# Other places for the W_fc tiles, and quantising behind the gelu, in the first fc stage

### What is the reference?

```python
# x: (16, 2048, 1024); W_r, W_i: (1024, 1024); W_fc: (4096, 1024); W_proj: (1024, 4096)
def absmean(W):
    gamma = mean(abs(W)) + 1e-6
    return sign(W / gamma) * minimum(round(abs(W / gamma)), 1.0)      # -1, 0, 1
def attn(x):
    r, i = sigmoid(x @ W_r.T), sigmoid(x @ W_i.T)
    log_a = 8.0 * r * log_sigmoid(lambd)
    a, b = exp(log_a), sqrt(maximum(1 - exp(2 * log_a), 0)) * (i * x)
    return h     # h[t] = a[t] * h[t-1] + b[t] along the sequence
def ffn(x):
    h = gelu(x @ absmean(W_fc).T, approximate=False)
    h = layernorm(h, ln_w, ln_b)
    return h @ absmean(W_proj).T
x = x + attn(layernorm(x))
x = x + ffn(layernorm(x))
```

### What was edited?

`FC_PLACE` puts more of the tiles that are quantised early into P places (the last of them is tile 14 instead of 19) and the first three X tiles later (15, 18 and 19 instead of 7, 10 and 14). Six tiles instead of four are quantised ahead of step 0. In a step the gelu, the square and the scaling are queued first; then come the clamps of the tiles that the step before had begun, the scaled copies of new ones, and W_proj's sums. Tile indices reach 31 in step 16 instead of 18. The sums start at step 3 instead of 5 and go on until 29 instead of 28, and ScalarE's are held back in steps 19 to 21 instead of 20. Supertile 1's statistics run one step later (`late=9`). `quant_a`, `quant_b`, `wp_load` and `wp_abs_next` are as they were.

```diff
@@ -173,8 +173,8 @@
             wcast[(key, e)] = p.dma(dst[:, e * D:(e + 1) * D], src[e, :, :], f"d_w{key}{e}", "gpsimd")
 
 
-    FC_PLACE = ("F0 G0 Q0 P0 F1 P1 P2 X0 F2 P3 X1 G1 F3 P4 X2 P5 "
-                "F4 G2 P6 P7 F5 X3 L0 G3 F6 L1 R0 G4 F7 G5 G6 G7").split()
+    FC_PLACE = ("F0 G0 Q0 P0 F1 P1 P2 P3 F2 P4 P5 G1 F3 P6 P7 X0 "
+                "F4 G2 X1 X2 F5 X3 L0 G3 F6 L1 R0 G4 F7 G5 G6 G7").split()
     fc_tile = {}
     p.wait("sync", wcast[("i", 1)])
     for h in range(NH):
@@ -507,7 +507,7 @@
 
     ln_first = {}
 
-    def feed(k, ln1_next, before_gelu=None, late=0):
+    def feed(k, ln1_next, after_gelu=None, late=0):
 
         prep1 = {}
         rows1 = None
@@ -518,12 +518,12 @@
             fc_group(k, h)
             if h >= 4 and h % 4 == 0:
                 stat3(k, h // 4 - 1)
-            if before_gelu:
-                before_gelu(h)
             gelu(k, h)
             gsquare(k, h)
             if h >= 4:
                 gscale(k, h - 4)
+            if after_gelu:
+                after_gelu(h)
             if ln1_next is not None:
                 n = h - late
                 if n in (2, 4, 6, 8):
@@ -758,10 +758,13 @@
 
     fc_a = {}
 
-    def fc_quant(h):
+    fc_open = []
+
+    def fc_quant_a(h):
         eng = "vector" if h % 4 == 3 else "scalar"
         z = FC_PLACE[h]
-        fc_a[z], wfc_ready[h] = quant(eng, place(z), fc_tile[h], tok_inv_fc, 0, wfc_q[:, h * D:(h + 1) * D], [])
+        sl, fc_a[z] = quant_a(eng, place(z), fc_tile[h], tok_inv_fc, 0)
+        fc_open.append((h, sl, fc_a[z]))
         if z[0] == "X":
             p.wait("sync", fc_a[z])
             load_x_pair(1, 2 * int(z[1]))
@@ -769,19 +772,25 @@
             p_done[int(z[1])] = fc_a[z]
             wp_load()
 
-    fc_next = 4
+    def fc_quant_b():
+        while fc_open:
+            h, sl, ta = fc_open.pop(0)
+            wfc_ready[h] = quant_b(sl, ta, wfc_q[:, h * D:(h + 1) * D], [])
+
+    fc_next = 6
 
     def feed0_gelu(h):
         nonlocal fc_next
-        while fc_next < min(NH, 4 + -(-3 * (h + 1) // 2)):
-            fc_quant(fc_next)
+        fc_quant_b()
+        while fc_next < min(NH, 6 + -(-3 * (h + 1) // 2)):
+            fc_quant_a(fc_next)
             fc_next += 1
-        if h % 4 == 0:
-            p.wait("scalar", fc_a[f"G{h // 4}"])
+        if h % 4 == 3 and h < NH - 1:
+            p.wait("scalar", fc_a[f"G{(h + 1) // 4}"])
         if h == 16:
             ln_first[(1, 0)] = [fc_a["L0"]]
             ln_first[(1, 1)] = [fc_a["L1"]]
-        while wp_n < NH and wp_n in wp_in_order() and h >= 5 + 0.72 * wp_n and not (h == 20 and wp_n % 4 != 3):
+        while wp_n in wp_in_order() and h >= 3 + 0.82 * wp_n and not (h in (19, 20, 21) and wp_n % 4 != 3):
             wp_abs_next(h)
         if h == 30:
             p.wait("tensor", *[wp_abs[i] for i, s in wp_seq])
@@ -872,10 +881,13 @@
         for i in (4 * n + 3, 4 * n, 4 * n + 1, 4 * n + 2):
             wp_quant_b(i)
 
-    for h in range(4):
-        fc_quant(h)
+    for h in range(6):
+        fc_quant_a(h)
+        if h % 2:
+            fc_quant_b()
     gsq_first[:] = [fc_a["Q0"]]
-    feed(0, 1, before_gelu=feed0_gelu, late=8)
+    p.wait("scalar", fc_a["G0"])
+    feed(0, 1, after_gelu=feed0_gelu, late=9)
     assert wp_n == NH and fc_next == NH
     slot_read["A0"] = slot_read["A1"] = [fc_tok[(0, NH - 1)]]
     weights_step(0)
```

### What did one profiled run look like?

One profiled execution on the slowest core, in us unless ns is written; L12 is line 12 of the kernel. 1 busy time (PEld: TensorE's weight loads), 2 busy tenths in 40 slices (PEclk: granted clock), 3 DMA queues, 4 the chain that ended last, 5 costly groups with the idle time before them and its releaser, 6 DMA issues.

```text
span 1352.8 us, 18484 instructions; the slowest of 8 cores (1345.7 to 1352.8 us)
## 1 busy us (share of the span) xinstructions
PE 1237.1 (91%) x6144; PEld 525.1 (39%) x6264; DVE 842.5 (62%) x1522; ACT 755.3 (56%) x1166; POOL 23.7 (2%) x44
## 2 busy tenths in 40 slices
PE   2744777989999999999999999999999999999998
PEld 0212223444444444444444444444444434444443
DVE  3687767876557737666557836676557835676333
ACT  3687797853558363864458363864468273851320
POOL 2000001200000000000000000000000000000000
PEclk8876889999999999999999999999999999999999
DMA  9962774522000210012000210012000210000001
GB/s 179 291 214 92 226 242 160 171 94 76 1 1 25 62 40 1 8 48 71 0 1 24 63 40 0 9 47 71 1 1 24 72 30 1 9 31 24 1 24 39
DMA packets 32783, 85.14 MB, mean 63 GB/s; under 512 B 4016, under 2 KB 4016, under 8 KB 32688
## 3 DMA queue, kind: packets, MB, share of 16 engines
q1 hardware_dynamic: 26928, 67.16, 15.8%
q0 software_dynamic: 5760, 16.78, 4.8%
HBM read 71.34 MB, written 16.78 MB: 65 GB/s over the span
## 4 chain that ended last, share of the span: by engine, by line
PE 72%; ACT 11%; issue 6%; DVE 6%; DMA 5%; SPq 0%; DVEq 0%; ACTq 0%; POOL 0%; POOLq 0%
PE yp L566 30%; PE gp L443 25%; PE gp L324 12%; PE pS L470 2%; DMA wp_f<-wfc 2%; DMA wp_f<-wp 1%; PE pS L260 1%; ACT g_f L453 1%; ACT gp L336 1%; ACT qi L638 1%; ACT gp L342 1%; DMA wi_q<-wi 1%; PE pS L242 1%; PE yp L242 1%; ACT t_a L346 1%
## 5 line engine op out<-in xcount | busy, mean ns | idle before, releaser
L443 PE MATMUL gp<-ln,wfc_f 128*128 128x512 bf16 x1996 | 459.9, 384 | 7.3 <-DVE wfc_f L644 3.0
L566 PE MATMUL yp<-g_f,wp_f 128*128 128x512 bf16 x2004 | 451.2, 379 | 3.5 <-DVE tmp L582 1.0
L453 ACT ACTIVATE g_f<-gp 128x512 bf16<-128x512 f32 x256 | 151.9, 597 | 341.7 <-PE gp L443 336.9
L443 PEld LDWEIGHTS gp<-ln,wfc_f 128*128 128x128 fp8e4 x2048 | 196.2, 99 | 267.6 <-issue 49.4
L566 PEld LDWEIGHTS yp<-g_f,wp_f 128*128 128x128 fp8e4 x2048 | 198.1, 98 | 252.3 <-issue 17.8
L459 DVE TENSOR_TENSOR gsq_f<-g_f 128x512 bf16<-128x512 bf16 x256 | 108.7, 425 | 233.7 <-ACT g_f L453 217.1
L324 PE MATMUL gp<-ln,wr_q 128*128 128x512 bf16 x498 | 125.2, 389 | 19.8 <-DVE ln L308 12.1
L324 PE MATMUL gp<-ln,wi_q 128*128 128x512 bf16 x502 | 123.9, 388 | 7.2 <-DVE t_q L367 6.7
L487 DVE TENSOR_SCALAR g_f<-g_f,lnw_pp 128x512 bf16<-128x512 bf16 x256 | 86.9, 347 | 18.5 <-PE pS L470 18.5
L336 ACT ACTIVATE gp<-gp 128x1024 f32<-128x1024 f32 x64 | 64.4, 1007 | 41.2 <-PE gp L324 41.2
L324 PEld LDWEIGHTS gp<-ln,wr_q 128*128 128x128 bf16 x512 | 48.6, 99 | 88.3 <-issue 37.2
(11 more groups left out here) (153 smaller groups left out, 1062.1 us busy)
## 6 DMA issues: line engine op xcount, KB each, us to landing
wp_f<-wp SPq DMA_DIRECT2D x32, 512.0 KB, 6.3
y<-xb SPq DMA_DIRECT2D x64, 256.0 KB, 2.2
xb<-x SPq DMA_DIRECT2D x48, 256.0 KB, 3.2
ln<-wp POOLq DMA_DIRECT2D x10, 512.0 KB, 5.1
wp_f<-wp POOLq DMA_DIRECT2D x9, 512.0 KB, 6.0
xb<-x SPq DMA_DIRECT2D x8, 512.0 KB, 7.0
wfc_f<-wfc SPq DMA_DIRECT2D x8, 512.0 KB, 20.4
g_f<-wfc SPq DMA_DIRECT2D x8, 512.0 KB, 18.1
```

Source lines behind the costliest of these rows:

```text
L443: fn = lambda E, d=d: E.matmul(bank(h % 4), wfc_q[:, h * D + d * 128:h * D + (d + 1) * 128], ch(ln[k % 2], d), start=(d == 0), stop=(d == ...
L453: gelu_tok[(k, h)] = p.op("scalar", lambda E: E.activation(ch(g_sb, h), bank(h % 4), AF.Gelu))
L566: fn = lambda E, kh=kh: E.matmul(pY[b][:, :], wp_q[:, (d * NH + kh) * 128:(d * NH + kh + 1) * 128], ch(g_sb, kh), start=(kh == 0), stop=(k ...
```

### How long did it take before?

| what | value |
|---|---|
| time, median of 3 runs | 1354.14 us (1353.8 to 1479.46) |
| profiled execution, its own time | 1354.36 us |
| span of the profiled core (4) | 1352.8 us; cores 1345.7 to 1352.8 us |
| PE / DVE / ACT busy over the span | 91% / 62% / 56% |
| the stage of the change | from 117.48 us (first tile quantised) to 212.6 us (last gelu's end) |
| granted TensorE clock, 120 to 160 / 160 to 200 / 320 to 360 us | 0.84 / 0.88 / 1.00 |

### Did it help?

About level: a run takes 0.33% more time than it did.

The kernel got slower: 1358.71 us in the median of 7 runs, against 1354.03 us. The ratio is 1.0033, with a 95% interval of 1.0024 to 1.0043. In some executions the cores of one die show a lower granted clock and take longer; the medians here are over all executions, and the ratios leave out those of 1394 us and more. The forecast was 1347.3 us, with a range of 1341.5 to 1353.5.

What follows compares the result with a forecast made beforehand. ScalarE was taken to end last in the first supertile's first fc stage, so gains come only from its idle time: 5.8 + 2 - 1 = 6.8 us, from 1354.1 to 1347.3 us, between 1341.5 and 1353.5.

Steps and rivals of the forecast that it cites:

- 5.8 us less for W_proj: First fc stage of the first supertile: ScalarE's 5.8 us of waits for W_proj tiles not yet landed go almost wholly.
- nothing for VectorE: Same stage: ScalarE's two waits of 1.6 us for a tile VectorE quantised (under G1 and G3) stay.
- 2 us less for TensorE: Same stage: of ScalarE's 7.7 us of waits for TensorE, some 2 us go, as sums lie more evenly over the last steps.
- 1 us more for x: Same stage: 1 us is taken off the gain for x tiles that now load later.
- the way to the other side: x's second and third pair load behind five or more W_proj tiles; ScalarE stalls longer than 5.8 us, at 1357 us.

### Why was the prediction wrong?

The main cause of the slowdown is the first x pair, which loads too late. The new places moved its tile from 7 to 15 and the W_proj tiles ahead of it, so on the profiled core its load is issued at 141.4 us behind eleven W_proj loads, and lands after ScalarE has begun to wait for it. ScalarE stands still for 3.1 us in the mean of the cores, and TensorE, which has the statistics of that x ahead of the next fc group, waits behind it. With that one tile put two places ahead, the square's wait was gone, the ratio to the kernel before fell from 1.0033 (1.0024 to 1.0043) to 1.0008 (0.9998 to 1.0018), and the stage fell from 97.9 to 94.6 us; before the change it took 93.6. The Trainium skill, "DMA: Bandwidth & Descriptors", section "Queues, rings and completion order", says that each SDMA engine consumes the descriptors of a ring in order. The trace agrees: the pair landed after all eleven W_proj tiles asked for ahead of it, and took 10.4 us from issue to landing in the mean of the cores; asked for behind six tiles, with at most one of them still on its way, it took 4.1 us.

The forecast added up ScalarE's idle time: 5.8 us less for W_proj, nothing for VectorE, 2 us less for TensorE, 1 us more for x, so 6.8 us less in all. Measured, in the mean of the cores, it was 5.85 us less for W_proj, 2.5 us more for VectorE, 3.6 us more for TensorE, 3.1 us more for x and 0.5 us more for a variance row, so 3.8 us more in all, and the stage got 4.3 us longer. Step by step:

- The 5.8 us of waits for W_proj were to go almost wholly, and to come off the time. They went, 5.85 us to 0. That these microseconds would come off the time was the step that failed: with the x load brought forward, ScalarE's idle time in the stage is 16.6 us, against 16.3 us before the change. W_proj's 5.85 us are replaced by 3.2 us for TensorE, 2.5 us for VectorE and 0.5 us for the variance row. So the change without its late load gains nothing that can be measured. The smaller of the two W_proj waits before the change, 1.5 us in the mean, stood ahead of gelu 9. On the profiled core it was 1.3 us and worth next to nothing, since the matmuls of that gelu had only just ended when the sum behind the tile was done. TensorE's timeline there, before the change, read from 142 to 146 us:

```profile
142.50 3.80 PE L443 MATMUL gp<-ln,wfc_f 128*128 128x512 bf16 x9
```

  Nine matmuls reach to 146.3 us, so the eighth, the last of gelu 9's, ends at about 146.0 (an estimate), and the gelu began at 146.09. After the change the same gelu waits 2.4 us in the mean of the cores, now for TensorE. The larger wait, 4.35 us in the mean, stood ahead of gelu 11 and hid nothing. ScalarE's and TensorE's timelines before the change, core 4:

```profile
155.10 1.06 ACT L615 ACTIVATE wp_f<-wp_f 128x1024 f32<-128x1024 f32 x1 [4.51 <-DMA wp_f<-wp]
```

```profile
148.73 3.63 PE L443 MATMUL gp<-ln,wfc_f 128*128 128x512 bf16 x16
```

  These sixteen matmuls are those of gelus 11 and 12, and they end at 152.4 us, while gelu 11 begins only at 156.16. That gain was real where it stood: with the x load brought forward, gelu 11 begins 2.3 us earlier in the stage than before the change. It was lost again by gelu 19, which begins 0.9 us later than before: in that kernel ScalarE waits 3.1 us for VectorE ahead of gelu 12, where it had waited 1.6 us, and 2.5 us for TensorE ahead of gelus 13 to 19, where it had not waited.
- The two waits for VectorE were to stay. They grew from 3.2 to 5.7 us. I had named the postponed clamps that VectorE now does ahead of the tile that ScalarE needs, but priced them at nothing. Their worth is less than their length: with both tiles quantised by ScalarE a step earlier, 5 us of waits went, the stage got 2.1 us shorter, and the waits for TensorE grew by 2.5 us.
- For x tiles that load later I took off 1 us. ScalarE waited 3.1 us, and the stage got 3.4 us shorter without it. I looked at the second and third pair, three steps ahead of their use, and named a stall there as the way to the other side, at 1357 us. The mechanism was that one; the pair was the first, asked for in step 6 and needed in step 9 behind eleven loads.
- TensorE was to be waited for 2 us less, as the sums lie more evenly. The waits ahead of gelus 29 to 31 did fall from 4.5 to 2.3 us, but the waits for TensorE in all rose from 6.8 to 10.4 us, at gelus 9 and 19 above all (2.4 and 1.7 us, next to none before). Nor are the sums a gain in themselves: by the conditions in the code, the changed kernel has queued 20 sums ahead of gelu 22 and the one before 24, of about 1.05 us each on ScalarE. With the x load brought forward it is 1.6 us ahead there and 1.0 us behind at gelu 31. Spreading the four sums of step 22 over two steps left the time at 1354.82 us, against 1354.58.
- The range held 1341.5 to 1353.5 us, and the change came out 5.2 us above it: the terms for VectorE, x and TensorE were each too low, and together they outweighed W_proj's.

Was it the order, gelu first? Not by itself, as far as the runs show. With the old order and the four tiles ahead put back and the new places kept, the kernel took 1357.1, 1357.1 and 1361.0 us, ratio 1.0039 (1.0023 to 1.0055), but there x was asked for behind twelve W_proj tiles and ScalarE waited 5.1 us for it; the old order with an early x load was not run. What the order does to the statistics is seen apart from that: with x brought forward and the quantising queued behind supertile 1's squares as well, the stage took 91.4 us instead of 94.6. Of that, 1.6 us were lost after the stage, 1.3 of them in a wait of ScalarE's for the mean of W_proj's absolute values, which that order also puts off. The ratio to before, 1.0004 (0.9982 to 1.0027), doesn't tell it from the kernel before; nine of its ten executions took 1351.6 to 1354.0 us, so a gain of about a microsecond is possible but not shown.

### What carries over to other kernels?

When loads share one queue, emptying places earlier does not only bring those loads forward: it puts them ahead of everything that is asked for later, so look for the load with the least slack behind them. Before a wait is counted as a gain, look at what the other engine was doing at its end; here, on the profiled core, the matmuls of the next gelu ended within about a tenth of a microsecond of the work that had waited 1.3 us. Where the wait hides nothing, as with the one of 4.5 us, look further down: the gain can be lost again to waits that the same change makes longer. An operand that another engine needs in the same step can be made by the engine that needs it, or a step earlier; that was worth 2.1 us of the stage while x came late, and nothing measurable (94.4 against 94.6 us) once x was early.

### What did the runs show of the hardware?

A wait of TensorE's cost more here than its own length. After the change TensorE was idle from 139.3 to 143 us, for squares that VectorE had not done. The windows of that kernel (columns as in the windows shown first, the granted clock third from the end):

```profile
132.00:139.00 7.00, 7.00 (x40) 3.05 (x32) 6.74 (x12) 5.42 (x8) 0.00 (x0) 1.00 0.48 171
139.00:143.90 4.90, 1.27 (x10) 0.17 (x8) 4.49 (x9) 4.75 (x7) 0.00 (x0) 0.81 0.99 307
143.90:147.60 3.70, 3.70 (x13) 1.34 (x10) 3.70 (x7) 0.79 (x2) 0.00 (x0) 0.50 0.98 271
```

The granted clock is 1.00 while it works and 0.50, that is 1.2 GHz, in the 3.7 us after the wait. The group of eight that begins there takes about 3.7 us, as ScalarE's gelu at 147.64 us shows, and another at full clock 1.90 us. The Trainium skill, "TensorE: Matmul & The Clock Gate", section "What's actually happening", lists two states in its table, 1.2 and 2.4 GHz; the 1.00 and 0.50 of these windows agree. The kernel before has such a group at the same place, behind an idle time of 3.08 us:

```profile
142.50:146.00 3.50, 3.50 (x13) 1.33 (x10) 3.50 (x6) 2.16 (x3) 0.00 (x0) 0.52 0.69 254
```

There ScalarE's own wait for a W_proj tile covered it on this core; with that wait gone, in a stage where ScalarE is the busier engine, the slow group was what the gelu waited for.
